# A graph network on one core: one gathered tile per round moved to SyncE, and the edge pass's eighth tile taken as feature columns

## What was changed

In the convolution passes, tile 6 of the last group of each round is no longer gathered by GpSimd. SyncE loads its 128 source addresses into registers, 16 for each group of the round, and issues one DMA of 256 bytes for each row. It may start once the slot's last use is added, and the slot's sum waits for all of them. In the edge pass, seven groups of eight take their eighth tile by columns of the normalised features (VectorE 48, ScalarE 80), which TensorE multiplies by the source half of W1 into the PSUM that already holds the target's half; ScalarE applies the relu to that tile straight from PSUM. The features must stay in SBUF for that, so the sums of the edge pass lie over the old x and t buffers, and the updated x goes to DRAM and is loaded again chunk by chunk for the output.

```diff
+ROW_SLOT, ROW_TILE = SLOTS - 1, GT - 2
 COL_BUFS = 4
+VALUES = 16
+EDGE_DVE, EDGE_FIRST = 48, VALUES
+EDGE_AHEAD = 4
+FULL_SLOT = SLOTS - 1
+OUT_BUFS = 3
...
+    edge_addr_row = nc.dram_tensor("edge_column_addresses", (G, P), I32, kind="Internal").ap()
+    x_tab = nc.dram_tensor("updated_rows", (NP, D), F32, kind="Internal").ap()
...
+        return not (p == "edge" and s == FULL_SLOT) and not (isinstance(g, int) and g >= G - 1)
...
-        return COL_TILE if has_columns(p, g) else tiles(g)
+        if p in CONVS and s == ROW_SLOT:
+            return ROW_TILE
+        return COL_TILE if has_columns(p, g, s) else tiles(g)
...
+        xt_sb = sb("xt_sb", [P, 2, NB, D])
+        x_sb, t_sb = xt_sb[:, 0], xt_sb[:, 1]
+        messages = xt_sb[:, :, :, :].rearrange("p k b d -> p (k b d)")
...
+        edge_addr_rows = acc[:, RE:RE + 2 * P].bitcast(I32).rearrange("p (k e) -> p k e", k=2)
+        h_bytes = acc[0:D, :].bitcast(U8)
+        H_BASE = nc.lookup_mloc(acc).addr
...
+        edge_cols = spare[0:D, 0:COL_BUFS * P].rearrange("d (k e) -> d k e", e=P)
+        row_idx = spare[0:1, 0:P].bitcast(I32)
+        x_rows, out_rows = (spare[:, at:at + OUT_BUFS * CB * D].rearrange("p (k b d) -> p k b d", k=OUT_BUFS, d=D)
+                            for at in (COL_BUFS * P, COL_BUFS * P + OUT_BUFS * CB * D))
...
+        def copy_edge_columns(eng, copy, g, s, first, end, copied=None):
+
+            if not has_columns("edge", g, s):
+                return
+            half = index_half("edge", s)
+            eng.wait_ge(col_idx_loaded[half % 2], (half // 2 + uses(g, s, SLOTS)) * 16 + 16)
+            if not (isinstance(g, int) and g < COL_BUFS):
+                eng.wait_ge(expanded, g - COL_BUFS + 3)
+            eng.sem_inc(any_turn, 1)
+            out = edge_cols[:, s % COL_BUFS, :].bitcast(U8)
+            for e in range(first, end, VALUES):
+                row = edge_idx[0:1, half % 2, s % HALF, e:min(e + VALUES, end)]
+                for j, node in enumerate(load_addresses(eng, row, H_BASE)):
+                    last = copy(out[:, 4 * (e + j):4 * (e + j) + 4], h_bytes[:, bass.ds(node, 4)])
+            if copied is not None:
+                last.then_inc(copied, 2 if s + 1 == FULL_SLOT else 1)
...
+                def load_row_indices(first, h):
+                    at = h * (P // 2)
+                    group = first + ROW_SLOT
+                    if not isinstance(group, int):
+                        group = nc.s_assert_within(group, 0, G - 1, skip_runtime_bounds_check_because=
+                                                   "the loop ends before the last rounds")
+                    sp.dma_start(row_idx[:, at:at + P // 2],
+                                 addr_row[bass.ds(group, 1), ROW_TILE * P + at:ROW_TILE * P + at + P // 2]
+                                 ).then_inc(row_idx_loaded[h], 16)
+
+                def fetch_part(g, s):
+                    turn = CONVS.index(p) * ROW_TURNS + uses(g, s, SLOTS)
+                    h = s // HALF
+                    if s == 0:
+                        sp.wait_ge(added[p], g + 2)
+                        sp.sem_inc(any_turn, 1)
+                    if s % HALF == 0:
+                        sp.wait_ge(row_idx_loaded[h], turn * 16 + 16)
+                        sp.sem_inc(any_turn, 1)
+                    at = s * VALUES
+                    for j, node in enumerate(load_addresses(sp, row_idx[0:1, at:at + VALUES])):
+                        sp.dma_start(gath[at + j:at + j + 1, ROW_SLOT, ROW_TILE, 0:D],
+                                     u_flat[p][bass.ds(node * (D // 4), D)].rearrange("(a d) -> a d", a=1)
+                                     ).then_inc(rows_fetched[h], 16)
+                    if s % HALF == HALF - 1 and not (isinstance(g, int) and g // SLOTS + 1 >= ROW_TURNS):
+                        load_row_indices(g - s + SLOTS, h)
+
...
+                    if has_rows(p, g):
+                        fetch_part(g, s)
...
+            def store_x(c):
+                sp.wait_ge(x_updated, c + 1)
+                sp.dma_start(x_tab[bass.ds(c * CN, CN), :].rearrange("(b p) d -> p b d", p=P),
+                             x_sb[:, bass.ds(c * CB, CB), :]).then_inc(x_stored, 16)
+
+            def store_x_list(chunks, when):
+                for c in chunks:
+                    store_x(c)
+                store_sources(chunks, when)
...
+            def load_x(c, k=0):
+                sp.wait_ge(out_ready, c + 1)
+                sp.dma_start(x_rows[:, k], x_tab[bass.ds(c * CN, CN), :].rearrange("(b p) d -> p b d", p=P)
+                             ).then_inc(x_loaded[0], 16)
...
+                if s % HALF == 0 and not (isinstance(g, int) and g + HALF >= G):
+                    sp.wait_ge(cols_by_dve, g + 2 * (G - 1) + HALF + 1)
+                    sp.wait_ge(cols_by_act, g + 2 * (G - 1) + HALF + 1)
+                    sp.sem_inc(any_turn, 1)
+                    load_edge_indices(g + HALF, s + HALF)
...
-            for_groups(sp, load_window, {SLOTS - 1: lambda c, g: store_out(c)})
+                             out_rows[:, k]).then_inc(out_stored, 16)
+            for_groups(sp, load_window, {1: lambda c, g: load_x(c), SLOTS - 1: lambda c, g: store_out(c)})
...
+            with sp.If(is_ordered(sp) < 1):
+                for c in range(AHEAD):
+                    load_x(c)
+                    store_out(c)
+            sp.wait_ge(out_ready, AHEAD + 1)
+            for c in range(AHEAD, CHUNKS):
+                sp.dma_start(x_rows[:, c - AHEAD], x_tab[c * CN:(c + 1) * CN, :].rearrange("(b p) d -> p b d", p=P)
+                             ).then_inc(x_loaded[0], 16)
...
+            def sums(p):
+                return acc if p in CONVS else messages
...
+            def edge_columns(g, s):
+                copy_edge_columns(dve, take_column, g, s, 0, EDGE_FIRST)
+                copy_edge_columns(dve, take_column, g, s, EDGE_FIRST, EDGE_DVE, cols_by_dve)
 
             def add_messages(g, s):
-                k, n = s % 2, tiles(g)
+                k, n = s % 2, pool_tiles("edge", g, s)
                 dve.wait_ge(expanded, g + 3)
-                dve.wait_ge(gathered["edge"][s], gathered_count(g, s))
+                dve.wait_ge(gathered["edge"][s], pool_count("edge", g, s))
                 dve.tensor_tensor(hidden[:, k, 0:n, :], ps_e[:, k, 0:n * H].rearrange("p (c f) -> p c f", f=H),
                                   gath[:, s, 0:n, :], ALU.add).then_inc(messages_added, 1)
                 stage_next("edge", g, s)
...
+            dve.wait_ge(h_copied, CHUNKS + 2)
+            for g in range(2):
+                edge_columns(g, g)
...
-
-            dve.wait_ge(rows_ready["edge"], CHUNKS)
-            dve.tensor_tensor(x_sb[:, :, :], x_sb[:, :, :],
-                              eb2_bc[:, :].unsqueeze(1).to_broadcast([P, NB, D]), ALU.add).then_inc(x_biased, 1)
+            for g in range(2, EDGE_AHEAD):
+                edge_columns(g, g)
+
...
                 if two_ahead:
                     make_onehot("edge", g + 2, s % 2)
+                later = (g + EDGE_AHEAD, (s + EDGE_AHEAD) % SLOTS)
+                has_later = not isinstance(g, int) or g + EDGE_AHEAD < G
+                if has_later:
+                    copy_edge_columns(dve, take_column, *later, 0, EDGE_FIRST)
+                if two_ahead:
                     add_messages(g + 2, (s + 2) % SLOTS)
-
-            def finish(c, k):
+                if has_later:
+                    copy_edge_columns(dve, take_column, *later, EDGE_FIRST, EDGE_DVE, cols_by_dve)
+
+            def finish(c, k, n=0, stored=None):
+                dve.wait_ge(x_loaded[0], c * 16 + 32 if stored is None else CHUNKS * 16 + 16)
+                dve.wait_ge(out_stored, (c if stored is None else stored) * 16 + 16)
+                dve.tensor_tensor(x_rows[:, n], x_rows[:, n], eb2_bc[:, :].unsqueeze(1).to_broadcast([P, CB, D]),
+                                  ALU.add).then_inc(x_updated, 1)
                 dve.wait_ge(product_ready["edge"], c + 1)
+                dve.wait_ge(x_updated, c + CHUNKS + 1)
                 for j in range(CB):
-                    b = bass.ds(c * CB + j, 1)
                     last = dve.scalar_tensor_tensor(
-                        out=t_sb[:, b, :].rearrange("p a d -> p (a d)"), in0=ps_z[:, k, j * D:(j + 1) * D],
-                        scalar=rcnt[:, b], in1=x_sb[:, b, :].rearrange("p a d -> p (a d)"),
+                        out=out_rows[:, n, j, :], in0=ps_z[:, k, j * D:(j + 1) * D],
+                        scalar=rcnt[:, bass.ds(c * CB + j, 1)], in1=x_rows[:, n, j, :],
                         op0=ALU.mult, op1=ALU.add)
                 last.then_inc(out_ready, 1)
 
-            dve.wait_ge(x_biased, 1)
             dve.sem_inc(out_ready, 1)
+            dve.sem_inc(out_stored, 16)
             for_groups(dve, edge_group, {3: lambda c, g: finish(c, 0)})
 
             def sweep_messages(g, n, j):
@@ -963,7 +1096,11 @@
 ```

(129 more changed lines are left out.)

22 lines of the change are left out of this document (8 added, 14 removed).

## The computation

```python
h = jnp.maximum(_layernorm(x), 0.0)
x = x + _L0_gnn_ref(h, edge_index, ...)      # two gcn_conv
h = jnp.maximum(_layernorm(x), 0.0)
x = x + _L1_gnn_ref(h, edge_index, ...)      # edge network

def gcn_conv(x, edge_index, W, b, n):        # edges and self loops
    norm = dinv[src] * dinv[dst]
    return segment_sum((x @ W)[src] * norm[:, None], dst, n) + b

# edge network, edges and self loops
h = relu(concatenate([x[src], x[dst]], -1) @ W1 + b1)    # 128 hidden
out = segment_sum(h @ W2 + b2, dst, n) / clip(counts, 1)[:, None]
```

## Baseline

| | |
|---|---|
| time, median of 3 runs | 5649.64 us (5644.03 to 5651.69) |
| profiled execution | 5644.12 us, span 5642.3 us |
| GpSimd (POOL) busy | 4123.0 us, 73% |
| ScalarE (ACT) busy | 3299.6 us, 58% |
| VectorE (DVE) busy | 3090.6 us, 55% |
| TensorE (PE) busy | 2942.4 us, 52% |
| chain that ended last | POOL 58%, issue 21%, ACT 12%, DVE 3%, PE 2% |

### Profiler output for the unedited kernel

How to read it: one execution, slowest core, us unless ns; L and a number is a source line. 1 busy time by engine, 2 the same in 40 slices (tenths; PEclk the granted TensorE clock), 3 DMA queues, 4 the chain that set the end, 5 groups by cost and what they waited for, 6 DMA issues and landing times.

```text
span 5642.3 us, 109792 instructions
## 1 busy us (share of the span) xinstructions
PE 2942.4 (52%) x15876; PEld 2663.3 (47%) x15877; DVE 3090.6 (55%) x25008; ACT 3299.6 (58%) x29212; POOL 4123.0 (73%) x4416
## 2 busy tenths in 40 slices
PE   4454444444444455555545555676555555555555
PEld 3344444444444344444444444565555555555555
DVE  5576666666666477776666667443333333333333
ACT  4898888888888699999988889421111111111111
POOL 2677777777777677777777777577777777777776
PEclk9656565555556665555555555577777777777787
DMA  2211111111111111111111111233333333333332
GB/s 51 45 29 30 30 30 30 31 30 30 30 30 30 27 28 31 32 32 32 32 34 32 32 32 31 68 105 85 84 85 86 85 86 86 86 86 86 86 86 75
DMA packets 275429, 292.60 MB, mean 52 GB/s; under 512 B 129044, under 2 KB 180386, under 8 KB 274358
## 3 DMA queue, kind: packets, MB, share of 16 engines
q0 software_dynamic: 137568, 192.36, 14.0%
q1 hardware_dynamic: 136012, 94.14, 5.9%
q10 hardware_dynamic: 1168, 0.30, 0.0%
HBM read 261.61 MB, written 24.87 MB: 51 GB/s over the span
## 4 chain that ended last, share of the span: by engine, by line
POOL 58%; issue 21%; ACT 12%; DVE 3%; PE 2%; ACTq 1%; DVEq 1%; DMA 1%; POOLq 1%; SPq 0%
POOL gath L537 58%; ACT hidden L1043 10%; ACTq L336 1%; PE ps_a L1237 1%; DVE hidden L796 1%; PE ps_z L1220 0%; DVEq L336 0%; DVEq L373 0%; PE ps_a L1172 0%; ACT b_win L1049 0%; DVE hi_hot L665 0%; DVE onehot L616 0%; PE ps_z L1210 0%; POOLq L543 0%; ACT acc L1037 0%
## 5 line engine op out<-in xcount | busy, mean ns | idle before, releaser
L537 POOL DMA_INDIRECT gath<-conv_table,idx x2736 | 2582.1, 944 | 883.0 <-issue 830.2
L1043 ACT ACTIVATE hidden<-acc 64x4 uint8 x28080 | 2762.9, 186 | 244.7 <-issue 235.0
L1237 PE MATMUL ps_a<-onehot,gath 128*64 128x128 f32 x5472 | 1243.2, 419 | 1498.8 <-DMA gath<-conv_table,idx 1076.6
L796 DVE TENSOR_REDUCE hidden<-acc 64x4 uint8 x21840 | 1589.4, 165 | 793.9 <-issue 791.8
L537 POOL DMA_INDIRECT gath<-source_table,idx x1563 | 1510.9, 967 | 509.2 <-issue 475.7
L1237 PEld LDWEIGHTS ps_a<-onehot,gath 128*64 128x64 f32 x5472 | 1098.4, 224 | 1563.9 <-issue 930.2
L1136 ACT ACTIVATE hidden<-hidden 128x1024 f32<-128x1024 f32 x196 | 206.6, 1054 | 1690.3 <-DVE hidden L913 1690.3
L1348 PE MATMUL ps_e<-b_win,onehot_t 128*128 128x128 f32 x3126 | 657.8, 396 | 813.5 <-DVE onehot_t L901 813.5
L1348 PEld LDWEIGHTS ps_e<-b_win,onehot_t 128*128 128x128 f32 x3126 | 611.3, 300 | 849.9 <-issue 470.1
L913 DVE TENSOR_TENSOR hidden<-ps_e,gath 128x1024 f32<-128x1024 f32 x196 | 239.4, 1221 | 1258.5 <-DMA gath<-source_table,idx 1243.2
L744 DVE TENSOR_TENSOR onehot<-ps_a,rel_col 128x1024 f32<-128x1024 f32 x588 | 715.2, 1216 | 123.3 <-issue 114.8
(11 more groups left out here) (131 smaller groups left out, 1163.3 us busy)
## 6 DMA issues: line engine op xcount, KB each, us to landing
rel_bc<-relative_targets_bf SPq DMA_DIRECT2D x196, 256.0 KB
gath<-conv_table,idx POOLq DMA_INDIRECT x2736, 2.4
gath<-source_table,idx POOLq DMA_INDIRECT x1563, 2.5
b_win<-target_table SPq DMA_DIRECT2D x196, 64.0 KB
source_table<-onehot_t SPq DMA_DIRECT2D x25, 256.0 KB, 2.5
target_table<-hidden SPq DMA_DIRECT2D x25, 256.0 KB, 2.5
conv_table<-t_sb SPq DMA_DIRECT2D x5, 640.0 KB, 7.7
conv_table<-t_sb SPq DMA_DIRECT2D x25, 128.0 KB, 2.0
```

Of the source, the lines that this page charges most:

```text
L537: pool.indirect_dma_start(out=gath[:, s, c, 0:width], out_offset=None, in_=table, in_offset=bass.IndirectOffsetOnAxis(ap=idx[:, s, c:c + 1 ...
L796: columns = column_steps(dve, lambda out, col: dve.tensor_reduce(out.unsqueeze(2), col.unsqueeze(2), AX_X, ALU.max), p, 0, BY_DVE, cols_by ...
L1043: columns = column_steps(act, lambda out, col: act.activation(out, col, ACT.Copy), p, BY_DVE, BY_COLS, cols_by_act)
L1237: last = pe.matmul(ps_a[0:lhs.shape[1], k, 0:W], lhs, onehot[:, k, c, :], start=(c == 0), stop=(c == n - 1))
```

## A guess before measuring

The prediction took GpSimd's gathers to set the edge pass's pace, with SyncE's fetch just inside the convolution round. It summed 5650 − 217 (edge) − 15 (convolutions) + 2 (ends) to 5420 us, range 5365 to 5600.

## Measured

The edit cost 0.67% of the run time.

The kernel after the change takes 5684.61 us (median, 5682.4 to 5690.3) where the kernel before takes 5647.41 us on the same chip: 1.0067 of the time, 95% interval 1.005 to 1.0084. It is slower by 37 us.

The account below looks back on a forecast made before the run.

Parts of the forecast that it names:

- GpSimd sets the pace of the edge pass, and 171 gathers fewer are worth 217 us: Edge pass: GpSimd's gathers, 1.268 us each, set the pace; removing 171 is worth 217 us, nearly all of which should show.
- the sum had 2 us: Ends of the edge pass: storing x and filling the first columns cost a few us, entered as 2 us.
- ScalarE's 80 columns hide behind GpSimd: Edge pass: a ScalarE column group takes about 9.5 us, a round some 68 us, hidden behind GpSimd's 72.3 us.
- The fetch is about 60 us and just fits into a round of 70: Convolutions: SyncE's 128 row DMAs at 0.4 us plus 1 us of register loads a group fit inside the 70 us round.
- The 7 us for landing, sum and release: Convolutions: after a fetch of about 60 us, landing, sum and release add some 7 us to the round.
- the expected 15 us of gain: Convolutions: net gain counted for removing 48 gathers while SyncE fetches the rows, 15 us.
- The strongest way to the other side is this fetch, at 0.62 us a row, with 6,200 us: Convolutions: fetch takes 79 us, round 86 us or more; 48 rounds lose some 780 us; slower overall was given 0.20.
- The removal of 48 convolution gathers is worth 60 us at most, and less since ScalarE is close to GpSimd's pace: Convolutions: 48 gathers are some 60 us, but less was expected, as ScalarE and VectorE already work close to GpSimd's pace.

## Review

### Why the prediction was wrong

The main cause: SyncE issues 128 single-row DMAs a round, one every 0.417 us with 1.24 us for every 16 addresses, and with its lists and stores that is 69.57 us of work of its own (a round that neither waits nor branches, from the run with a second place for the rows), in a round that was 69.9 us before in the first convolution and 68 to 70 us in the second. Then come some 5 us in which it returns to the loop's start and, beside that, waits for the slot's last sum. The round became some 74.7 us in both convolutions, and TensorE and GpSimd stood waiting for the rows. That cost 223.5 us: with the fetch undone and the edge part kept, the kernel took 5461.1 us, where the whole change took 5684.6 us and the kernel before 5646.6 us. With only half of the rows fetched it took 5399.2 us.

Point by point:

- *GpSimd sets the pace of the edge pass, and 171 gathers fewer are worth 217 us.* The mechanism was right and the size a little off: the edge part alone is worth 185 us. In that run the gathers that stay took 0.981 us in the mean instead of 0.967 us, some 20 us over 1,392 of them; why was not tested. Another 16.0 us is a single wait of GpSimd near the start of the pass, where the chain of the whole change runs over ScalarE's first columns (50.8% from 3900 to 4000 us); the sum had 2 us for all that storing x and these columns cost at the ends.
- *ScalarE's 80 columns hide behind GpSimd.* Right, with little room: some 9 us a column group (8.85 us between two relus in the changed pass; 9.5 us were expected), against 9.04 us of GpSimd. In the first part of the pass, from 4000 to 4500 us, the chain followed back from the end of that stretch runs over ScalarE's column copies for 48.6% of the time, while GpSimd waits 2.4 us there in all.
- *The fetch is about 60 us and just fits into a round of 70.* This is the step that failed. The row price was nearly right (0.417 us measured, 0.4 us expected), the load of 16 addresses was 1.24 us instead of 1 us, and the term left out what else SyncE does in the same order: two lists of row addresses, two lists of column addresses, the table's store, the semaphores and the return to the loop's start. From the first address load to the last row it was 66.9 us in the first convolution (1229.83 to 1296.76) where 60 us were expected, and another 8.1 us passed until the next first load. The 7 us for landing, sum and release were about right: 6.4 us in the second convolution, where they decide. So the round that was put at 67 us, 3 us inside the 70, took 75 us, 5 us outside, and it is paid 48 times: the expected 15 us of gain became 223.5 us of loss. Of the 8 us, row price and address loads are some 4 us (128 × 0.017 and 8 × 0.24); the rest is what the term left out.
- *The strongest way to the other side is this fetch, at 0.62 us a row, with 6,200 us.* The mechanism was named, with a price a half too high; that price was the distance of two large DMAs with other address arithmetic between them, and most such pairs in the same stretch of the edge pass stood 0.51 to 0.52 us apart. The measured 0.417 us lies close to the expected price and still turned the sign, since the margin was 3 us in 70.
- *The removal of 48 convolution gathers is worth 60 us at most, and less since ScalarE is close to GpSimd's pace.* With half of the rows the rounds of the first convolution fell to 68.7 us and the gain was 62 us, so ScalarE did not stand in the way of these gathers. It was close: in the second convolution of that run the chain from 2200 to 2900 us runs over its column copies for 58.5% of the time.

Two readings of the trace fell on the way. The first was that the fetch is too long because it may start only when the slot's last sum is added. SyncE waits for that sum 47.1 us in the whole execution of the change. With a second place for the rows, which needed a loop of two rounds, the kernel took 5530.9 us: 154 us came back, and 70 us stayed above the kernel without the fetch. The second was that the return of the loop is the price: with SyncE's loop of two rounds and one place the kernel took 5634.6 us, since the wait then showed (114.2 us) where the return had covered it. Neither alone is the cause. What is left when the wait is gone and half of the returns is the issuing itself.

The Trainium skill's page "Perfetto Trace Analysis", section "What 'DMA-bound' means", counts among the bounds the sequencer that issues the DMAs, recognised by a track that is solid with DMA slices. This case agrees on the bound, but not on the sign of it: the DMA slices are 0.22 us of each 0.417 us, and the rest is register work and gaps, so the track of a bound sequencer here is little more than half full even while the rows go out. On the branch, the Trainium skill's page "Advanced Engine Details and Errata", section "Control Flow Timing", gives about 51 ns for a branch that is always taken and about 108 ns for compare-and-branch; the compare-and-branch at the loop's end is 0.05 us in the trace, but 2.4 to 3.2 us of idle time stand behind it. The same page of the Trainium skill says in its section "ISA Cache" that only two lines of 256 instructions are held. The traces agree that the size of the loop's body matters: some 420 recorded instructions a turn go with 2.4 to 3.2 us behind the branch, and some 230, in the run with half of the rows, with 0.25 us. But 420 is still fewer than two such lines hold, and no run changed the size of the body alone, so the cause of the idle time stays open.

### What to carry to other kernels

An engine that only issues DMAs has a budget too: add up all that stands in its order (row DMAs, address loads, lists, stores, the loop's return) and compare it with the round before moving work to it. Here the forecast left 3 us of 70 free and the sum was 8 us short, and whatever is missed is paid every round; with half of the rows the whole gain was there. When two changes come together, measure one alone: here one of them was worth 185 us, and the other hid it.

### What the runs showed of the hardware that was not expected

- A DMA of one 256-byte row with an address from a register costs SyncE 0.417 us from one to the next, though the DMA instruction itself is 0.22 us; two of the large DMAs of the edge pass lay 0.51 to 0.62 us apart before.
- Behind the branch to the start of its loop SyncE was idle 2.4 to 3.2 us with some 420 recorded instructions in a turn, 2.4 to 2.9 us with some 840 (the loop of two rounds), and 0.25 us with some 230 (half of the rows). In the first convolution of the change another 1.9 to 2.3 us followed behind the round's first semaphore instruction, in the second not. When the return goes, a wait that ran beside it shows.
- While it issued rows, SyncE paused 0.33 to 0.42 us after every 128 of its recorded instructions (in the change at 1325.24, 1346.35 and 1367.89 us, for example), in the loop of one round as in that of two. With half of the rows these pauses are all but gone.
- GpSimd's gathers in the edge pass rose from 967 to 985 ns each in the mean once ScalarE and VectorE copied columns there; most stayed at 944 ns and some took 1.0 to 1.6 us. In the convolutions, where the two copy columns as well, the mean is 944 ns before and after. The cause is open.
